# Three-operand low halves in the scan phase, and a split one-pass product for the embedding correction

## The chip, the core and the metric

The kernel runs on one core of a Trainium2 chip. The metric is the device time of one execution in microseconds; three runs of the kernel before took 4,922.88, 4,924.0 and 4,931.89 us. PE is the matmul engine (PEld its weight load), DVE the vector engine, ACT the scalar engine, POOL GpSimd, SP the engine whose queue issues most transfers.

## The reference, cut to what matters

One layer on 8 sequences of 512 tokens, width 1,024, all in float32.

```python
base  = orig_W[ids_in]                                 # gather, 8000 x 1024
delta = ((trainable_W @ A_w.T + A_b) @ B_w.T + B_b)    # 64 rows of 1024
h = base + where(token is one of the 64 ids, delta[its index], 0)
# a state-space block on layernorm(h): D = 2048 channels, N = 16 states
u, gate = split(layernorm(h) @ W_in.T)
u = silu(causal_conv(u, 4 taps) + conv_b)
dt, B, C = rmsnorm of the three parts of u @ Wx.T
delta = softplus(dt @ Wdt.T + dt_bias)
state = exp(delta * A) * state + delta * u * B         # over 512 steps
y = (sum over N of state * C + u * D_param) * silu(gate)
h = h + y @ W_out.T
# a gated low-rank layer on layernorm(h): top 16 of 64 experts, rank 8
h = h + (z * gate) @ B_w.T * 2
```

## The kernel before, in words

The program has four phases, one after the other, each with its own buffers; every engine has its own list of instructions, written out by hand, and semaphores tie the lists together. Nothing reorders them.

**Precise products.** Where float32 accuracy is wanted in one pass of PE, a matrix is split in two: a high half, its value rounded to the type F32R, and a low half, the difference. Three one-pass products (high x high, low x high, high x low) then stand for one float32 product. ACT writes the high half (a copy into an F32R tile), DVE the low half (a subtraction). A matmul of plain F32 tiles runs as two passes instead.

**The first phase** (`first_phase`, names that begin with emb) walks over 32 tiles of 128 tokens. For tile i, DVE compares the 128 token ids with the 64 trainable ids (`mask`, L407 and L410): `hit` is a 0/1 matrix, 64 ids by 128 tokens. PE multiplies it with the table of 64 correction rows (`correct`, L272), which gives the correction of each token in PSUM (`p_tab`, one buffer). DVE adds it to the gathered embedding rows (`token`, L439), takes mean and variance, and normalises (`norm`, L453). PE turns the tile (`turn`, L282), ACT copies it to the high half (`high`, L338) and, for the first 8 tiles, to a plain copy (L341), DVE subtracts the low half (L484). In step t, PE does the correction of tile t+3, a half projection, the turning of tile t+1, and in some steps a second half projection and a small product; DVE does the masks of tile t+3, the sum and statistics of tile t+2, the norm of tile t+1, the three taps of a finished column, and the low half of tile t. From step 4 to step 29, 36 half projections (`project`, L292, four plain F32 matmuls each) make 18 columns of the convolution's input ahead of the scan phase; ACT applies the first tap (L349), DVE the other three (L460). The gathers are issued by POOL, all other transfers by SP. Before the loop the table is made: PE multiplies the small factors (L257, L262), DVE masks repeated ids (L418 to L427) and writes the table (L430). Every engine waits for all 13 constants (`consts`) first.

**The scan phase** (`mamba_phase`, ssm) runs 128 steps, 16 blocks of 128 channels in each of 8 sequences. A step has 8 groups of 128x1024: ACT makes the decay, POOL the input (L826), DVE runs the scan (L1177) and for six of the groups the product with C (L1187), POOL that of the other two (L833), PE sums over the states by transposed products (L891) and projects a block of the next sequence. In the first sequence each step also splits the weights of a block: two parts of 128x1024, high half by ACT (L1083), low half by DVE (`low_w`, L1209, 32 in all): one between the groups 3 and 4, one behind group 7. Once per further sequence the normalised dt is split (`low_dt`, L1204, 7 in all, 64x512).

The **output phase** and the **expert phase** follow; the change touches neither.

Of the kernel before, what the change touches and what calls it, by code (L numbers as in the profile page):

```python
# [7 lines left out]
F32R = mybir.dt.float32r  # L8
I32 = mybir.dt.int32
U32 = mybir.dt.uint32  # L10
ALU = mybir.AluOpType
ACT = mybir.ActivationFunctionType
AX_X = mybir.AxisListType.X

P = 128
BATCH, L = 8, 512
H = 1024
KH = H // P
VOCAB = 8000
N_IDS, INNER = 64, 16  # L20
D, N, R, TAPS = 2048, 16, 64, 4
# [60 lines left out]
def first_phase(nc, io, scr, dt_hl, xln_next):  # L82

    NT, NU = BATCH * TT, DT + 2
    with ExitStack() as ctx:
        m = Mem(nc, ctx, "emb")
        ids_row = m.sb("ids_row", [N_IDS, BATCH * L], I32)
        tok_col = m.sb("tok_col", [P, NT], I32)
        wrap = m.sb("wrap", [P, NT], F32)
        row_f = m.sb("row_f", [P, NT], F32)  # L90
        row_of = m.sb("row_of", [P, NT], U32)
        id_col = m.sb("id_col", [N_IDS, 1], I32)
        id_row = m.sb("id_row", [N_IDS, N_IDS], I32)
        same = m.sb("same", [N_IDS, N_IDS])
        lower = m.sb("lower", [N_IDS, N_IDS])
        first = m.sb("first", [N_IDS, 2])
        tw = m.sb("tw", [P, KH, N_IDS])
        aw = m.sb("aw", [P, KH, INNER])
        ab = m.sb("ab", [INNER, 1])
        bw = m.sb("bw", [INNER + 1, H])  # L100
        hid = m.sb("hid", [INNER + 1, N_IDS])
        table = m.sb("table", [N_IDS, H])
        ident = m.sb("ident", [P, P])
        diff = m.sb("diff", [N_IDS, 2, P], I32)
        hit = m.sb("hit", [N_IDS, 2, P])
        row = m.sb("row", [P, TT, 1], U32)
        gather = m.sb("base", [P, TT, H])
        h0 = m.sb("h0", [P, 2, H])
# [16 lines left out]
        xn = m.sb("xn", [XP, L])  # L125
# [3 lines left out]
        p_tab = m.ps("p_tab", [P, H])  # L129
# [6 lines left out]
        chain = m.sem("chain")  # L136


        table_ok = m.sem("table_ok")
        hid_ok = m.sem("hid_ok")  # L140
        wdt_ok = m.sem("wdt_ok")
        norm_ok = m.sem("norm_ok")
# [20 lines left out]
        x_mm = m.sem("x_mm")  # L163
        u_st = m.sems("u_st", 2)
        block = ctx.enter_context(nc.Block())
        N_CONST = 13


        begin, last = TT, NT - 3
# [12 lines left out]
        @block.sync  # L182
        def _(sp):
            for dst, src in (
                (ids_row[:], io["tok_row"].partition_broadcast(N_IDS).rearrange("p a n -> p (a n)")),
                (id_row[:], io["ids_row"].partition_broadcast(N_IDS).rearrange("p a n -> p (a n)")),
                (tok_col[:], io["tok_col"]), (id_col[:], io["ids_col"]), (lower[:], io["lower"]),
                (tw[:], io["tw"]), (aw[:], io["aw"]), (ab[:], io["ab"]),
                (bw[0:INNER, :], io["bw"]), (bw[INNER:INNER + 1, :], io["bb"]), (ident[:], io["ident"]),
                (rms_w[:], io["rms_w"]), (rms_mean[:], io["rms_mean"]),  # L190
            ):
                sp.dma_start(dst, src).then_inc(consts, 16)
            for s in range(2):
                sp.sem_inc(h0_st[s], 16)
                sp.sem_inc(x_st[s], 16)
                sp.sem_inc(u_st[s], 16)

            def store_h0(i):
                sp.wait_ge(h0_ok, i + 1)
                sp.dma_start(one(scr["h0"], i), h0[:, i % 2]).then_inc(h0_st[i % 2], 16)  # L200

            def load_wu(j):
                if j >= 3:
                    sp.wait_ge(u_mm, j - 2)
                sp.dma_start(wu[:, j % 3], one(io["wpack"], j % DT)[:, 0:KH * P]).then_inc(wu_ld[j % 3], 16)

            def store_u(j):
                sp.wait_ge(un_ok, j + 1)
                sp.dma_start(one(scr["u"], j), u_new[:, j % 2]).then_inc(u_st[j % 2], 16)

            for i in range(2):
                store_h0(i)
            sp.dma_start(wx[:], io["wpack"][:, :, WU:WU + XC].rearrange("d p n -> p d n")).then_inc(wx_ld, 16)
            sp.dma_start(wdt_f[:], io["wpack"][:, 0:R + 1, WU + XC:WP].rearrange("d r n -> r d n")).then_inc(wx_ld, 16)
            for t in range(STEPS):
                if t + 2 < NT:
                    store_h0(t + 2)
                if t < NT:
                    sp.wait_ge(lo_ok, t + 1)
                    sp.dma_start(one(scr["xln"], t).rearrange("p e k n -> p (e k n)"),  # L220
                                 xhl[:, t % 2].bitcast(F32).rearrange("p e h -> p (e h)")).then_inc(x_st[t % 2], 16)
                if t < 3:
                    load_wu(t)
                for j in made_in(t - 1):
                    if j + 3 < NU:
                        load_wu(j + 3)
                    store_u(j)
                if t in range(NT - TT, NT):
                    v = t - (NT - TT)
                    for s in range(2):  # L230
                        sp.wait_ge(x_st[s], 16 * (TT + 1))
                    sp.dma_start(xln_next[:, v].bitcast(F32), one(scr["xln"], TT + v)).then_inc(wx_ld, 16)
                if t == WDT_AT + 1:
                    sp.wait_ge(wdt_ok, 2)
                    sp.dma_start(scr["wdt"].rearrange("d r e n -> r d e n"), wdt[:].bitcast(F32)).then_inc(wdt_ok, 16)
            sp.wait_ge(norm_ok, PRODUCT)
            sp.dma_start(one(scr["bc"], 0), xn[R:XP, :]).then_inc(wdt_ok, 16)
            for s in range(2):
                sp.wait_ge(h0_st[s], 16 * (NT // 2 + 1))
                sp.wait_ge(x_st[s], 16 * (NT // 2 + 1))  # L240
                sp.wait_ge(u_st[s], 16 * (NU // 2 + 1))
            sp.wait_ge(wdt_ok, 34)
            sp.wait_ge(wx_ld, 32 + 16 * TT)
# [10 lines left out]
        def _(pe):  # L254
            pe.wait_ge(consts, 16 * N_CONST)
            for k in range(KH):
                mm = pe.matmul(p_tab[0:INNER, 0:N_IDS], aw[:, k, :], tw[:, k, :],  # L257
                               start=(k == 0), stop=(k == KH - 1))
            mm.then_inc(table_ok, 1)
            pe.wait_ge(hid_ok, 2)  # L260
            for c in range(2):
                mm = pe.matmul(p_tab[0:N_IDS, 512 * c:512 * c + 512], hid[:, :], bw[:, 512 * c:512 * c + 512],  # L262
                               start=True, stop=True)
            mm.then_inc(table_ok, 1)
            pe.wait_ge(table_ok, 3)

            def correct(i):
                pe.wait_ge(hit_ok, i + 1)
                if i:
                    pe.wait_ge(h0_ok, i)  # L270
                for c in range(2):
                    mm = pe.matmul(p_tab[:, 512 * c:512 * c + 512], hit[:, i % 2, :],  # L272
                                   table[:, 512 * c:512 * c + 512], start=True, stop=True)
                mm.then_inc(tab_mm, 1)

            def turn(i):
# [47 lines left out]
        def _(act):  # L324
            act.wait_ge(table_ok, 1)
            act.wait_ge(hid_ok, 1)
            nc.scalar.activation(hid[0:INNER, :], p_tab[0:INNER, 0:N_IDS], ACT.Identity,
                                 bias=ab[:, 0:1]).then_inc(hid_ok, 1)
            act.wait_ge(chain, 1)

            def deviation(i):
                act.wait_ge(mv_ok, i + 1)
# [53 lines left out]
        def _(dve):  # L386
# [16 lines left out]
            def mask(i):  # L403
                s, link = i % 2, next(links)
                if i >= 2:
                    dve.wait_ge(tab_mm, i - 1)
                dve.tensor_tensor(diff[:, s], ids_row[:, P * i:P * i + P],  # L407
                                  id_col[:, 0:1].to_broadcast([N_IDS, P]), ALU.bitwise_xor).then_inc(chain, 1)
                dve.wait_ge(chain, link)
                dve.tensor_scalar(hit[:, s], diff[:, s], 0, None, ALU.is_equal).then_inc(hit_ok, 1)  # L410

# [3 lines left out]
            for i in range(TT):  # L415
                find_row(i)

            dve.tensor_tensor(id_row[:], id_row[:], id_col[:, 0:1].to_broadcast([N_IDS, N_IDS]),  # L418
                              ALU.bitwise_xor).then_inc(chain, 1)
            dve.wait_ge(chain, 5)  # L420
            dve.tensor_scalar(same[:], id_row[:], 0, None, ALU.is_equal).then_inc(chain, 1)
# [5 lines left out]
            dve.tensor_scalar(first[:, 1:2], first[:, 0:1], -1.0, 1.0, ALU.mult, ALU.add).then_inc(chain, 1)  # L427
            dve.wait_ge(chain, 9)
            dve.wait_ge(table_ok, 2)
            dve.tensor_scalar(table[:], p_tab[0:N_IDS, :], first[:, 1:2], None, ALU.mult).then_inc(table_ok, 1)  # L430

            def token(i):
                s = i % 2
# [36 lines left out]
            for t in range(STEPS):  # L470
# [14 lines left out]
                if t == WDT_AT:  # L485
# [4 lines left out]
                                     op0=ALU.mult, op1=ALU.mult).then_inc(norm_ok, 1)  # L490
# [5 lines left out]
def mamba_phase(nc, io, scr, dt_hl, xln):  # L496
# [9 lines left out]
    with ExitStack() as ctx:  # L506
        m = Mem(nc, ctx, "ssm")
        w = m.sb("w", [P, 2, 2, WU], F32R)
# [650 lines left out]
        def _(dve):  # L1159
# [41 lines left out]
            def low_dt(b):  # L1201
                dve.wait_ge(norm_ok, link(b, PRODUCT))
                dve.wait_ge(norm_ok, link(b, HIGH))
                dve.tensor_tensor(dt_hl[0:R, 1], xn[0:R, :], dt_hl[0:R, 0], ALU.subtract).then_inc(norm_ok, 1)  # L1204

            def low_w(s, ps, part):
                dve.wait_ge(whi_ok, 2 * (2 * ps + s) + part + 1)
                at = slice(KH * P * part, KH * P * (part + 1))
                dve.tensor_tensor(w[:, s, 1, at], raw_w[:], w[:, s, 0, at], ALU.subtract).then_inc(wlo_ok, 1)  # L1209

            def step(s, ps, b, nxt=False, close=False, last_x=False, norm=False, make_u=True, split=False, turn=False):
                q = 2 * ps + s
# [631 lines left out]
```

## Time and profile before

| | |
|---|---|
| median of three runs | 4,924.0 us |
| profiled execution | 4,935.52 us, its span 4,933.7 us |
| first phase | 0 to about 300 us |
| scan phase | 302 to about 3,600 us, its first sequence 310 to 783 us |
| output and expert phase | the rest |
| busy share of the span | PE 91%, DVE 82%, POOL 65%, ACT 55% |
| mean granted clock of PE | 0.967 |

Shares over the whole span mix four phases with different limits, so they are read by stretch. PE's busy time is modelled: a PE that stands at 100% may still be waiting a little inside its pipeline. The profiled execution is one of several, and 11.5 us longer than the median.

### The profile page before, as it was taken

How to read it: one execution, taken by the hardware profiler on the slowest of the kernel's cores; microseconds unless marked ns; L12 is line 12 of the kernel's file. 1: busy time of each engine (PE TensorE's matmuls, PEld its weight loads, DVE VectorE, ACT ScalarE, POOL GpSimd, SP SyncE). 2: the span in 40 equal slices, each digit the busy share in tenths (PEclk: the TensorE clock that was granted, in tenths of full speed). 3: DMA queues.
4: the chain of work that ended last, by engine and by line, in shares of the span. 5: the costliest groups of instructions: out<-in, count | busy, mean ns of one | idle time of the engine just before them, and what ended most of it. 6: DMA issues, size and time to landing. Idle time of an engine off the chain costs nothing. (4 is left out here: it accounts for less than half of the span.)

```text
span 4933.7 us, 70433 instructions
## 1 busy us (share of the span) xinstructions
PE 4511.8 (91%) x22732; PEld 3487.7 (71%) x22732; DVE 4060.6 (82%) x3218; ACT 2701.6 (55%) x4809; POOL 3216.2 (65%) x1444
## 2 busy tenths in 40 slices
PE   8968888999999999999999999987676999998999
PEld 3446666777777777777777777766564888887998
DVE  6869999999999999999999999999995333334554
ACT  3456676777777677777677777765553111111111
POOL 1148888999999899899999999999992000000000
PEclk9989999999999999999999999998888999998999
DMA  8974446335444543643453364363345545552221
GB/s 272 323 283 138 153 157 248 143 136 211 158 143 144 217 143 129 233 144 135 167 203 140 130 236 143 132 223 138 132 139 186 147 139 148 146 142 92 77 85 68
DMA packets 375304, 804.50 MB, mean 163 GB/s; under 512 B 63243, under 2 KB 205227, under 8 KB 353612
## 3 DMA queue, kind: packets, MB, share of 16 engines
q1 hardware_dynamic: 365964, 769.40, 45.5%
q0 software_dynamic: 4608, 16.78, 1.1%
q10 hardware_dynamic: 4608, 16.78, 0.8%
q8 instruction: 64, 1.05, 0.1%
q14 instruction: 60, 0.49, 0.0%
HBM read 583.16 MB, written 219.69 MB: 163 GB/s over the span
## 5 line engine op out<-in xcount | busy, mean ns | idle before, releaser
L826 POOL TENSOR_TENSOR ssm_db<-ssm_du,ssm_b_all 128x1024 f32<-128x1024 f32 x1024 | 2420.1, 2396 | 55.9 <-DVE ssm_da L1177 23.6
L1177 DVE TENSOR_TENSOR_SCAN ssm_da<-ssm_da,ssm_db 128x1024 f32<-128x1024 f32 x768 | 1753.6, 2283 | 30.3 <-ACT ssm_da L1030 26.1
L872 PE MATMUL ssm_p_in<-xln_in,ssm_w 128*128 128x512 f32 x5712 | 1470.9, 410 | 38.8 <-ACT ssm_u_new L1054 38.6
L1030 ACT ACTIVATE ssm_da<-ssm_delta,ssm_par 128x511 f32<-128x511 f32 x2048 | 1328.1, 680 | 0.2 <-issue 0.2
L872 PEld LDWEIGHTS ssm_p_in<-xln_in,ssm_w 128*128 128x128 f32 x5712 | 1080.1, 193 | 310.9 <-issue 83.6
L891 PE MATMUL ssm_p_y<-ssm_ident,ssm_h 128*128 128x128 f32 x8192 | 1071.9, 282 | 176.6 <-POOL ssm_h L833 173.5
L891 PEld LDWEIGHTS ssm_p_y<-ssm_ident,ssm_h 128*128 128x128 f32 x8192 | 968.7, 146 | 341.4 <-POOL ssm_h L833 225.4
L1187 DVE TENSOR_TENSOR ssm_h<-ssm_da,ssm_c_all 128x1024 f32<-128x1024 f32 x768 | 940.3, 1224 | 35.0 <-PE ssm_p_y L891 8.8
L1337 PE MATMUL out_p_o<-out_wo_hl,out_y_hl 128*128 128x512 f32 x3072 | 701.5, 391 | 33.2 <-DVE out_wo_hl L1408 23.3
L833 POOL TENSOR_TENSOR ssm_h<-ssm_h,ssm_c_all 128x1024 f32<-128x1024 f32 x256 | 618.3, 2415 | 166.3 <-DVE ssm_h L1177 166.3
L1337 PEld LDWEIGHTS out_p_o<-out_wo_hl,out_y_hl 128*128 128x128 f32 x3072 | 578.4, 188 | 156.8 <-issue 32.4
L1177 DVE TENSOR_TENSOR_SCAN ssm_h<-ssm_da,ssm_db 128x1024 f32<-128x1024 f32 x256 | 583.2, 2278 | 0.3 <-PE ssm_p_y L891 0.3
L1028 ACT COPY ssm_da<-ssm_reset 128x2 f32<-128x2 f32 x1024 | 168.2, 164 | 709.0 <-DVE ssm_h L1187 564.5
L929 PE MATMUL ssm_p_in<-ssm_u_raw,ssm_taps 128*128 128x512 f32 x880 | 399.0, 596 | 0.0
L1395 DVE TENSOR_TENSOR out_h<-out_h,out_p_o 128x1024 f32<-128x1024 f32 x32 | 39.1, 1221 | 358.0 <-PE out_p_o L1337 358.0
L1347 ACT ACTIVATE out_g<-out_g 128x2048 f32<-128x2048 f32 x32 | 61.3, 1917 | 461.8 <-DVE out_h L1395 450.4
L929 PEld LDWEIGHTS ssm_p_in<-ssm_u_raw,ssm_taps 128*128 128x128 f32 x880 | 158.8, 190 | 160.5 <-issue 159.9
L1538 PE MATMUL ffn_p_z<-ffn_wz_hl,ffn_x_hl 128*128 128x320 f32 (+1 forms) x1536 | 215.6, 301 | 5.9 <-DVE ffn_x_hl L1686 5.9
L840 POOL TENSOR_TENSOR ssm_du<-ssm_delta,ssm_u 128x512 f32<-128x512 f32 x128 | 164.0, 1281 | 77.6 <-DVE ssm_delta L1193 77.6
L1538 PEld LDWEIGHTS ffn_p_z<-ffn_wz_hl,ffn_x_hl 128*128 128x128 f32 x1536 | 209.7, 192 | 6.7 <-DVE ffn_x_hl L1686 6.7
L916 PE MATMUL ssm_p_dt<-dt_hl,ssm_wdt 65*128 65x512 f32 x384 | 122.2, 429 | 90.3 <-DMA ssm_par<-in_par 33.4
L1060 ACT COPY ssm_yt<-ssm_p_y 128x512 f32<-128x512 f32 x128 | 74.9, 585 | 218.0 <-PE ssm_p_y L891 218.0
(150 smaller groups left out, 3460.2 us busy)
## 6 DMA issues: line engine op xcount, KB each, us to landing
ssm_w<-w_scratch SPq DMA_DIRECT2D x112, 2048.0 KB, 8.1
xln_scratch<-emb_xhl SPq DMA_DIRECT2D x32, 1024.0 KB, 5.6
ssm_u<-u_scratch SPq DMA_DIRECT2D x128, 256.0 KB, 2.9
ssm_b_all<-bc_scratch SPq DMA_DIRECT2D x64, 512.0 KB, 7.3
ssm_c_all<-bc_scratch SPq DMA_DIRECT2D x64, 512.0 KB, 10.2
ssm_taps<-in_taps SPq DMA_DIRECT2D x128, 256.0 KB, 8.3
w_scratch<-ssm_w SPq DMA_DIRECT2D x16, 2048.0 KB, 8.7
y_scratch<-ssm_y SPq DMA_DIRECT2D x128, 256.0 KB, 3.1
```

The source lines that it names most:

```text
L826: pool.tensor_tensor(db[:, j % DR], du[:, s:s + 1, :].to_broadcast([P, G, L]), b_all[:, G * j:G * j + G, :], ALU.mult).then_inc(db_ok, 1)
L833: pool.tensor_tensor(h[:, j % HR], h[:, j % HR], c_all[:, G * j:G * j + G, :], ALU.mult).then_inc(hc_pool, 1)
L840: pool.tensor_tensor(du[:, s], delta[:, s], u[:, s], ALU.mult).then_inc(du_ok, 1)
L872: mm = pe.matmul(bank[:].rearrange("p (t n) -> p t n", t=TT), w[:, s, a, at:at + P], xln[:, :, c, k, :], start=(k == 0 and n_ == 0), stop= ...
L891: mm = pe.matmul(p_y[:, at], h[:, j % HR, n_, at], ident[:], is_transpose=True, start=(j == 0 and n_ == 0 and t == 0), stop=(j == NG - 1 a ...
L929: mm = pe.matmul(p_in[:], taps[:, s, k, :], u_raw[:, TAPS - 1 - k:TAPS - 1 - k + L], start=(k == 0), stop=(k == TAPS - 1))
L1028: nc.scalar.copy(da[:, j % 2, :, 0:1], reset[:])
L1030: a = nc.scalar.activation(da[:, j % 2, n_, 1:L], delta[:, s, 1:L], ACT.Exp, scale=par[:, s, G * j + n_:G * j + n_ + 1])
L1177: dve.tensor_tensor_scan(at.rearrange("p n l -> p (n l)"), da[:, j % 2].rearrange("p n l -> p (n l)"), db[:, j % DR].rearrange("p n l -> p ...
L1187: dve.tensor_tensor(h[:, j % HR], da[:, j % 2], c_all[:, G * j:G * j + G, :], ALU.mult).then_inc(hc_ok, 1)
L1337: mm = pe.matmul(p_o[s][:, 512 * c:512 * c + 512], ys[s][:, a, k, :], wo_hl[:, e, k, 512 * c:512 * c + 512], start=(k == 0 and n_ == 0), s ...
L1538: mm = pe.matmul(p_z[:, c, 0:at.stop - at.start], x_hl[:, a, k, :], wz_hl[:, e, k, at], start=(k == 0 and n_ == 0), stop=(k == KH - 1 and ...
```

## The change

Two edits that have nothing to do with each other.

The correction: the tiles of the id comparison get 128 partitions instead of 64, the ids twice. The table is made for both halves of the partitions (the small product's weights `hid` are written twice, so that its result stands in 128 rows), ACT copies it into an F32R tile `table_hl`, and DVE overwrites the lower 64 rows with the difference. `hit` is of type F32R and holds each 0/1 row twice. So one product over 128 rows adds high and low half. The two matmuls of a correction have the same shape of result as before, and take F32R tiles where they took F32.

The low halves of the scan phase: `tensor_tensor` with subtract becomes `scalar_tensor_tensor`, which multiplies the first tensor with 1.0 before it subtracts the second. Tiles, waits and places in the lists are the same.

```diff
-        ids_row = m.sb("ids_row", [N_IDS, BATCH * L], I32)
+        ids_row = m.sb("ids_row", [2 * N_IDS, BATCH * L], I32)
...
-        hid = m.sb("hid", [INNER + 1, N_IDS])
-        table = m.sb("table", [N_IDS, H])
+        hid = m.sb("hid", [INNER + 1, 2, N_IDS])
+
+        table = m.sb("table", [2 * N_IDS, H])
+        table_hl = m.sb("table_hl", [2 * N_IDS, H], F32R)
...
-        hit = m.sb("hit", [N_IDS, 2, P])
+        hit = m.sb("hit", [2 * N_IDS, 2, P], F32R)
...
-        N_CONST = 13
+        N_CONST = 15
...
-                (ids_row[:], io["tok_row"].partition_broadcast(N_IDS).rearrange("p a n -> p (a n)")),
+                (ids_row[:], io["tok_row"].partition_broadcast(2 * N_IDS).rearrange("p a n -> p (a n)")),
...
+                (id_col[0:N_IDS, :], io["ids_col"]), (id_col[N_IDS:, :], io["ids_col"]),
+                (lower[0:N_IDS, :], io["lower"]), (lower[N_IDS:, :], io["lower"]),
...
             for c in range(2):
-                mm = pe.matmul(p_tab[0:N_IDS, 512 * c:512 * c + 512], hid[:, :], bw[:, 512 * c:512 * c + 512],
+                mm = pe.matmul(p_tab[:, 512 * c:512 * c + 512], hid[:].rearrange("r e n -> r (e n)"),
+                               bw[:, 512 * c:512 * c + 512],
                                start=True, stop=True)
             mm.then_inc(table_ok, 1)
-            pe.wait_ge(table_ok, 3)
+            pe.wait_ge(table_ok, 5)
...
                     mm = pe.matmul(p_tab[:, 512 * c:512 * c + 512], hit[:, i % 2, :],
-                                   table[:, 512 * c:512 * c + 512], start=True, stop=True)
+                                   table_hl[:, 512 * c:512 * c + 512], start=True, stop=True)
...
-            nc.scalar.activation(hid[0:INNER, :], p_tab[0:INNER, 0:N_IDS], ACT.Identity,
-                                 bias=ab[:, 0:1]).then_inc(hid_ok, 1)
+            for e in range(2):
+                nc.scalar.activation(hid[0:INNER, e, :], p_tab[0:INNER, 0:N_IDS], ACT.Identity,
+                                     bias=ab[:, 0:1]).then_inc(hid_ok, 1)
             act.wait_ge(chain, 1)
+            act.wait_ge(table_ok, 3)
+            nc.scalar.copy(table_hl[:], table[:]).then_inc(table_ok, 1)
...
-            dve.tensor_scalar(table[:], p_tab[0:N_IDS, :], first[:, 1:2], None, ALU.mult).then_inc(table_ok, 1)
+            dve.tensor_scalar(table[:], p_tab[:, :], first[:, 1:2], None, ALU.mult).then_inc(table_ok, 1)
+            dve.wait_ge(table_ok, 4)
+            dve.tensor_tensor(table_hl[N_IDS:, :], table[N_IDS:, :], table_hl[N_IDS:, :], ALU.subtract).then_inc(table_ok, 1)
...
-                dve.tensor_tensor(dt_hl[0:R, 1], xn[0:R, :], dt_hl[0:R, 0], ALU.subtract).then_inc(norm_ok, 1)
+                dve.scalar_tensor_tensor(dt_hl[0:R, 1], xn[0:R, :], 1.0, dt_hl[0:R, 0],
+                                         op0=ALU.mult, op1=ALU.subtract).then_inc(norm_ok, 1)
...
-                dve.tensor_tensor(w[:, s, 1, at], raw_w[:], w[:, s, 0, at], ALU.subtract).then_inc(wlo_ok, 1)
+                dve.scalar_tensor_tensor(w[:, s, 1, at], raw_w[:], 1.0, w[:, s, 0, at],
+                                         op0=ALU.mult, op1=ALU.subtract).then_inc(wlo_ok, 1)
```

## Rows read from the trace of the kernel before

**Rows 1.** Busy tenths of the page, 40 slices of 123 us each.
```profile
DVE  6869999999999999999999999999995333334554
```
**Rows 2.** Waits of DVE, 320 to 3,560 us: line, releaser, us in total, times, longest.
```profile
DVE ssm_da L1177 <- ACT ssm_da L1030: 26.1, 9, 5.9
```
**Rows 3.** Busy by stretch: us; PE, PEld, DVE, ACT, POOL; clock, DMA share, GB/s.
```profile
310.00:783.00 473.00, 400.47 (x1987) 302.62 (x1988) 461.14 (x262) 316.01 (x571) 409.38 (x172) 0.93 0.51 174
```
**Rows 4.** Busy by stretch, the main part of the first phase.
```profile
64.00:277.00 213.00, 212.63 (x618) 95.95 (x617) 169.54 (x299) 103.61 (x125) 21.73 (x23) 1.00 0.87 310
```
**Rows 5.** Waits of DVE in the same stretch.
```profile
DVE emb_conv L460 <- ACT emb_conv L349: 24.4, 16, 5.0
DVE emb_h L439 <- PE emb_p_tab L272: 3.9, 2, 2.3
DVE emb_xhl L484 <- ACT emb_xf L341: 2.7, 2, 1.4
DVE emb_h L439 <- DMA h_scratch<-emb_h: 2.6, 2, 1.5
DVE emb_xhl L484 <- ACT emb_xhl L338: 2.3, 6, 0.4
```
**Rows 6.** Timeline of PE: start us, us, engine, line, operation; correction, half projection, last turning.
```profile
165.82 1.98 PE L272 MATMUL emb_p_tab<-emb_table,emb_hit 64*128 64x512 f32 x4
167.73 3.70 PE L292 MATMUL emb_p_u<-emb_xf,emb_wu 128*128 128x512 f32 x8
...
272.29 1.04 PE L282 MATMUL emb_p_tr<-emb_ident,emb_xln 128*128 128x128 f32 x8
```
**Rows 7.** Timeline of DVE: three taps, and the first copy of two tiles.
```profile
159.46 2.31 DVE L460 SCALAR_TENSOR_TENSOR emb_conv<-emb_p_u,emb_wx,emb_conv 128x511 f32<-128x511 f32 x3 [4.01 <-ACT emb_conv L349]
...
162.83 0.14 DVE L413 COPY emb_row<-emb_row_of 128x1 uint32<-128x1 uint32 x1
...
168.59 0.14 DVE L413 COPY emb_row<-emb_row_of 128x1 uint32<-128x1 uint32 x1
```
**Rows 8.** Timeline of the start: first correction, two token sums, first projection.
```profile
19.22 3.75 PE L272 MATMUL emb_p_tab<-emb_table,emb_hit 64*128 64x512 f32 x4 [1.99 <-DVE emb_hit L410]
...
23.06 1.22 DVE L439 TENSOR_TENSOR emb_h<-emb_base,emb_p_tab 128x1024 f32<-128x1024 f32 x1 [3.54 <-PE emb_p_tab L272]
...
28.27 1.22 DVE L439 TENSOR_TENSOR emb_h<-emb_base,emb_p_tab 128x1024 f32<-128x1024 f32 x1 [2.02 <-PE emb_p_tab L272]
...
65.66 5.05 PE L292 MATMUL emb_p_u<-emb_xf,emb_wu 128*128 128x512 f32 x8
```
**Rows 9.** DMA rate from 2 to 12 us, in 40 slices of 0.25 us.
```profile
GB/s 0 66 852 131 0 655 328 66 0 0 655 328 66 0 0 655 328 66 0 0 43 145 216 221 172 229 332 423 213 125 69 14 0 0 0 0 0 0 0 0
```
**Rows 10.** Timeline of PE in the scan phase: 24 one-pass matmuls in a row.
```profile
918.86 6.05 PE L872 MATMUL ssm_p_in<-xln_in,ssm_w 128*128 128x512 f32 x24
```
**Rows 11.** Busy by stretch, ahead of the first projection.
```profile
36.00:64.00 28.00, 23.86 (x51) 11.46 (x50) 21.89 (x44) 9.12 (x14) 3.74 (x4) 1.00 1.01 358
```
**Rows 12.** ACT's copies into F32R: ns min/median/max.
```profile
L1083 ACT CAST ssm_w<-ssm_raw_w x32: 1029/1037/1056, 308.8 to 784.9; 128x1024 fp32r<-128x1024 f32 x32
```
**Rows 13.** The low halves by line: duration in ns, min/median/max, first and last start.
```profile
L1209 DVE TENSOR_TENSOR ssm_w<-ssm_raw_w,ssm_w x32: 1199/1519/7209, 310.0 to 790.6; 128x1024 fp32r<-128x1024 f32 x32
...
L1204 DVE TENSOR_TENSOR dt_hl<-ssm_xn,dt_hl x7: 857/1834/1852, 783.2 to 3302.4; 64x512 fp32r<-64x512 f32 x7
```
**Rows 14.** Sum of the 32 weight halves over three stretches, 310 to 800 us.
```profile
sum 490.00, DVE 72.89; mean DVE 24.30
```
**Rows 15.** Timeline of DVE: a scan and two low halves.
```profile
479.31 2.28 DVE L1177 TENSOR_TENSOR_SCAN ssm_h<-ssm_da,ssm_db 128x1024 f32<-128x1024 f32 x1
481.50 7.19 DVE L1209 TENSOR_TENSOR ssm_w<-ssm_raw_w,ssm_w 128x1024 fp32r<-128x1024 f32 x1
...
501.80 1.20 DVE L1209 TENSOR_TENSOR ssm_w<-ssm_raw_w,ssm_w 128x1024 fp32r<-128x1024 f32 x1
```
**Rows 16.** Timeline of POOL beside the first of them.
```profile
473.55 11.75 POOL L826 TENSOR_TENSOR ssm_db<-ssm_du,ssm_b_all 128x1024 f32<-128x1024 f32 x5
```

More of the change, by code:

```diff
@@ L91, in first_phase @@
         row_of = m.sb("row_of", [P, NT], U32)
[L92 to L96, printed above, removed]
+        id_col = m.sb("id_col", [2 * N_IDS, 1], I32)
+        id_row = m.sb("id_row", [2 * N_IDS, N_IDS], I32)
+        same = m.sb("same", [2 * N_IDS, N_IDS])
+        lower = m.sb("lower", [2 * N_IDS, N_IDS])
+        first = m.sb("first", [2 * N_IDS, 2])
         tw = m.sb("tw", [P, KH, N_IDS])
@@ L100, in first_phase @@
         bw = m.sb("bw", [INNER + 1, H])
-        hid = m.sb("hid", [INNER + 1, N_IDS])
-        table = m.sb("table", [N_IDS, H])
+        hid = m.sb("hid", [INNER + 1, 2, N_IDS])
+        table = m.sb("table", [2 * N_IDS, H])
+        table_hl = m.sb("table_hl", [2 * N_IDS, H], F32R)
         ident = m.sb("ident", [P, P])
-        diff = m.sb("diff", [N_IDS, 2, P], I32)
-        hit = m.sb("hit", [N_IDS, 2, P])
+        diff = m.sb("diff", [2 * N_IDS, 2, P], I32)
+        hit = m.sb("hit", [2 * N_IDS, 2, P], F32R)
         row = m.sb("row", [P, TT, 1], U32)
@@ L184, in _ @@
             for dst, src in (
-                (ids_row[:], io["tok_row"].partition_broadcast(N_IDS).rearrange("p a n -> p (a n)")),
-                (id_row[:], io["ids_row"].partition_broadcast(N_IDS).rearrange("p a n -> p (a n)")),
-                (tok_col[:], io["tok_col"]), (id_col[:], io["ids_col"]), (lower[:], io["lower"]),
+                (ids_row[:], io["tok_row"].partition_broadcast(2 * N_IDS).rearrange("p a n -> p (a n)")),
+                (id_row[:], io["ids_row"].partition_broadcast(2 * N_IDS).rearrange("p a n -> p (a n)")),
+                (tok_col[:], io["tok_col"]),
+                (id_col[0:N_IDS, :], io["ids_col"]), (id_col[N_IDS:, :], io["ids_col"]),
+                (lower[0:N_IDS, :], io["lower"]), (lower[N_IDS:, :], io["lower"]),
                 (tw[:], io["tw"]), (aw[:], io["aw"]), (ab[:], io["ab"]),
@@ L259, in _ @@
             mm.then_inc(table_ok, 1)
-            pe.wait_ge(hid_ok, 2)
+            pe.wait_ge(hid_ok, 3)
             for c in range(2):
-                mm = pe.matmul(p_tab[0:N_IDS, 512 * c:512 * c + 512], hid[:, :], bw[:, 512 * c:512 * c + 512],
+                mm = pe.matmul(p_tab[:, 512 * c:512 * c + 512], hid[:].rearrange("r e n -> r (e n)"),
+                               bw[:, 512 * c:512 * c + 512],
                                start=True, stop=True)
             mm.then_inc(table_ok, 1)
-            pe.wait_ge(table_ok, 3)
+            pe.wait_ge(table_ok, 5)
             def correct(i):
@@ L407, in mask @@
                 dve.tensor_tensor(diff[:, s], ids_row[:, P * i:P * i + P],
-                                  id_col[:, 0:1].to_broadcast([N_IDS, P]), ALU.bitwise_xor).then_inc(chain, 1)
+                                  id_col[:, 0:1].to_broadcast([2 * N_IDS, P]), ALU.bitwise_xor).then_inc(chain, 1)
                 dve.wait_ge(chain, link)
@@ L416, in _ @@
                 find_row(i)
-            dve.tensor_tensor(id_row[:], id_row[:], id_col[:, 0:1].to_broadcast([N_IDS, N_IDS]),
+            dve.tensor_tensor(id_row[:], id_row[:], id_col[:, 0:1].to_broadcast([2 * N_IDS, N_IDS]),
                               ALU.bitwise_xor).then_inc(chain, 1)
```

## The prediction

> **What bounds the kernel now.** I read the tenths of the page first: DVE stands at 9 from slice 4 to slice 30 [rows 1]. That is the scan phase, 310 to about 3,600 us, and the grouped waits of DVE in it [rows 2] come to little: the largest is 26.1 us in 3,240 us. So there every microsecond that DVE works longer or shorter is a microsecond of the end. In its first image (310 to 783 us) DVE is busy 461.14 of 473 us, while PE has 72 us and POOL 64 us to spare [rows 3]; this is the stretch that holds the 32 low halves of the projection weights.
>
> The first phase (0 to 300 us) is another matter. From 64 to 277 us PE is busy 212.63 of 213 us, DVE 169.54, and the DMA share is 0.87 at 310 GB/s [rows 4]. DVE's waits there [rows 5] are mostly for ScalarE's first tap, which itself follows PE's projection: 24.4 us; 3.9 us more are for the correction itself. PE is the limit of this stretch, DVE the next, the DMA engines close behind.
>
> **The correction on PE.** Before 66 us and after it the same four passes take 3.75 us [rows 8] and 1.98 us [rows 6]: PE is at its lower clock level (1.2 GHz) in the one and at the upper (2.4 GHz) in the other, by these durations. At the upper one a correction holds PE from 165.82 to 167.73, 1.91 us [rows 6]. The changed one has two matmuls of one pass. Its price is in the scan phase: 24 one-pass 128x512 matmuls of F32R in 6.05 us, 0.25 each [rows 10], so 0.5 us, and about 1 us at the lower level. That takes 1.4 us from PE per tile, 25 times from the first projection on: 35 us of PE time, not of the end, since DVE becomes late next.
>
> DVE's own time per tile: from one row copy (162.83) to the next (168.59) 5.76 us without the taps of a column [rows 7], of which 0.4 us was a wait; taken as 5.35 busy. The three taps of a column add 2.31 us [rows 7]. The stretch has 26 tiles (4 to 29) and 18 columns, and one split of the delta weights, of the size of one tap group: 26 x 5.35 + 19 x 2.31 = 183 us, plus the 5.0 us that DVE waits for ScalarE's own copies [rows 5], 188 us. PE without the 35 us stands below that. Before, the stretch ran from 65.66 [rows 8] to the turning of the last of these tiles at 272.29 [rows 6], 206.6 us. So at most 18.5 us go. The DMA engines moved 310 GB/s here, and 358 GB/s at share 1.01 in the stretch from 36 to 64 us [rows 11], which I take as about their most; 206.6 us of traffic would fit into 206.6 x 310/358 = 179 us, so they are no bound on average, but with 95% of their most in use (310/358 x 206.6/188) the 2.6 us that DVE already waits for a store [rows 5] will grow. I allow 3 us: 15.5 us saved. Bounds: nothing, if the transfers queue up and eat it all; 28 us, if PE's floor alone decided (24.4 + 3.9 us of waits gone).
>
> **The correction's start.** The token ids go to 128 partitions, not 64. The DMA rates show the 1,024 KB of today as four bursts of a quarter MB, one per 1.25 us, up to 6.5 us [rows 9]; twice as much is 5 us more, everything behind it queues, and the first matmul waits for all constants. Then the table is copied by ScalarE (128x1024 into F32R: 1.04 us, [rows 12]) and its low half subtracted on DVE (1.2 us, [rows 13], the fastest of that size), where the first correction waited for the table alone: 2.4 us with the semaphores between. A second small activation on ScalarE is lost in the rounding. Together 7.5 us later.
> Against that stand the slow corrections that DVE waits for before the first projection. The first takes 3.75 us [rows 8], now 1. The second token came 5.21 us after the first (23.06 to 28.27) though DVE has only 3.2 us of work between: 2 us go; at the third about 1. The last correction ahead of the first projection gives 2.8 again. That is 8.5 us back. The tiles between run at DVE's and ScalarE's pace and stay. Net -1 us.
> One thing is lost: between 36 and 64 us PE was busy 23.86 of 28 us [rows 11], before the clock rose at 66 us, inside the first projection half (5.05 us, [rows 8]). With corrections of 1 us PE does less ahead of that half, and the rise may come some us later in it. That half takes 3.7 us at the upper level [rows 6]; at half speed as much again at most. I take +2 us (0 to 3.7).
>
> First phase: -15.5 - 1 + 2 = -14.5; I take -15 us, with bounds 0 and -27.
>
> **The low halves.** The 32 weight halves took 72.89 us on DVE [rows 14], 2.28 each: the fastest 1.199, the slowest 7.209 [rows 13]. The difference is waiting inside the instruction. The one at 481.50 took 7.19 us [rows 15] while POOL ran five products in a row from 473.55 to 485.3 [rows 16] and had more behind them; the one at 501.80 took 1.20 [rows 15]. Excess over 1.2 us: 72.89 - 32 x 1.2 = 34.5 us, all of it in DVE's chain. The 7 small low halves of dt (median 1.834, [rows 13]) hold some 12 us together, of which half could go.
> The changed instruction computes the same from the same two SBUF tensors, with a multiplication by 1.0 more. No row shows a three-operand instruction with both tensors in SBUF. Bounds by the nearest rows: 1.2 us if it runs at one element a cycle and does not wait; 2.28 us if it takes two cycles an element, as the scan at 479.31 seems to do over its 1,024 elements [rows 15]; and on top of either the waits of today. The two middle cases have one answer: at one cycle with today's waits, 2.28 us on average, nothing changes; at two cycles without waits, 32 x 2.28 = 73 us against 72.89. I take 0, because the nearest row is the same subtraction of the same tensors, and price the corners as rivals.
>
> The trace shows the waiting beside POOL, 7.19 against 1.20 us [rows 15, 16]. The Trainium skill (SBUF — State Buffer, section Who interferes with whom) says that a DVE instruction with two SBUF inputs contends with a GpSimd instruction that reads SBUF, whatever the instruction; the trace agrees for the two-operand form. By that rule this edit brings 0. A second rule of the Trainium skill speaks against the change: Vector Engine (DVE) Microarchitecture Reference, section Points that are easy to get wrong, says that a scalar-tensor-tensor with two SBUF sources that aren't bf16 runs at half throughput. No run here shows it; by it the sum would be 0 without the waits, and the slower rival below with them.
>
> **The sum.** The profiled execution took 4,935.5 us (span 4,933.7), 11.5 us above the median of 4,924.0. 4,935.5 - 15 + 0 = 4,920.5 on its own scale; from the median 4,909.
>
> **The rivals.**
> No waiting and one cycle an element. For: the excess of 34.5 us is real, and POOL and PE have room in that stretch [rows 3]. Against: the second tensor must come from SBUF as before. Then 34.5 + 7 x 0.9 = 41 us go besides the 15: 4,868 us. 20%.
> Two cycles and the waits kept, the slower side. Place: the 39 subtractions in DVE's chain. Price: 32 x (2.28 - 1.2) + 7 x 0.55 = 38 us more than today, less the 15: 4,947 us. It decides against the change as soon as the mean of a weight half is above 2.28 + 15/32 = 2.75 us. For: DVE's scan shows that such rates exist [rows 15]. Against: the two-tensor subtraction runs at one cycle. 12%.
> The first phase gives nothing back, because the DMA engines, at share 0.87 already [rows 4], queue up, or the 7.5 us at the start aren't made good: 4,921 us. For: 310 of 358 GB/s used. Against: DVE waited only 2.6 us for a transfer [rows 5]. 10%.
>
> **How the numbers follow.** Forecast 4,909 us: 58%, with its own range 4,898 to 4,918. Differences within 0.2% (10 us) can't be told from none here. Faster by more: the forecast's cases except those with under 10 us (51 of 58), and the first rival (20): 0.71. Within: 7 + 9 + 1 = 0.17. Slower: the two-cycle rival and little else: 0.12. The range that holds 8 of 10 goes from the first rival to the third, 4,864 to 4,922, and leaves out the slower rival.
>
> **What would show it.** Right: corrections of two matmuls of 0.25 us; PE with gaps between 64 and 277 us, and DVE's waits for the first tap mostly gone; the first correction at about 27 us instead of 19; the scan phase starting 15 us earlier; low halves between 1.2 and 7 us, mean near 2.3, and the step of the first image as long as before. Wrong: low halves all at 1.2 us (first rival), all well above 2.3 (slower rival), or DVE waiting for stores and gathers in the first phase (third).

## The result, and the profile after

The changed kernel takes 4,900.3 us (median of 5 runs, 4,897.2 to 4,903.5), the kernel before 4,922.9 in the same comparison: ratio 0.9952, interval 0.9938 to 0.9966. That is 22.6 us less. The forecast was 4,909, its own range 4,898 to 4,918.

The profiled executions lie further apart: the span falls from 4,933.7 to 4,901.7 us, by 32.0. To see where, both spans are cut at the same points of the program: the first correction, the first projection, the last turning among tiles 4 to 29 ([rows 6, 8] before), the first issue of the scan phase, and the first small low half of dt ([rows 13] before). Two more rows of before, the first matmul and the first issue of the scan phase:

```profile
11.28 1.89 PE L257 MATMUL emb_p_tab<-emb_tw,emb_aw 128*16 128x64 f32 x16 [11.28 <-DMA emb_rms_mean<-in_rms_mean]
...
302.45 0.35 SPq L627 DMA_DIRECT2D ssm_ident<-in_ident  x1
```

After, from the timeline of PE and SP's queue:

```profile
11.62 1.89 PE L261 MATMUL emb_p_tab<-emb_tw,emb_aw 128*16 128x64 f32 x16 [11.62 <-DMA emb_rms_mean<-in_rms_mean]
...
22.40 1.19 PE L277 MATMUL emb_p_tab<-emb_table_hl,emb_hit 128*128 128x512 f32 x2 [4.52 <-DVE emb_hit L418]
...
60.31 3.69 PE L297 MATMUL emb_p_u<-emb_xf,emb_wu 128*128 128x512 f32 x8
...
250.22 1.06 PE L287 MATMUL emb_p_tr<-emb_ident,emb_xln 128*128 128x128 f32 x8 [0.51 <-issue]
...
280.73 0.35 SPq L637 DMA_DIRECT2D ssm_ident<-in_ident  x1
```

| stretch | before | after | difference |
|---|---|---|---|
| start to first correction | 19.22 | 22.40 | +3.2 |
| to first projection | 46.44 | 37.91 | -8.5 |
| to last turning of tiles 4 to 29 | 206.63 | 189.91 | -16.7 |
| to the scan phase's first issue | 30.16 | 30.51 | +0.3 |
| to the first low half of dt | 480.7 | 471.8 | -8.9 |
| to the end of the span | 4,150.5 | 4,149.2 | -1.4 |

So 21.7 us are the first phase. In the main part of it PE is no longer always busy, and DVE is nearly as busy as PE; by stretch (us; PE, PEld, DVE, ACT, POOL; clock, DMA share, GB/s):

```profile
61.00:254.00 193.00, 172.56 (x564) 86.77 (x564) 170.08 (x299) 102.08 (x124) 21.60 (x23) 1.00 0.94 340
```

Beside [rows 4], PE now stands for 20 of 193 us where it had 0.4 of 213, and the DMA rate rose from 310 to 340 GB/s since the same bytes go in less time. DVE's waits in it, 61 to 250 us:

```profile
DVE emb_conv L470 <- ACT emb_conv L357: 9.4, 16, 1.4
DVE emb_h L449 <- DMA h_scratch<-emb_h: 2.8, 2, 1.5
DVE emb_xhl L494 <- ACT emb_xf L349: 2.7, 2, 1.4
DVE emb_xhl L494 <- ACT emb_xhl L346: 2.3, 6, 0.4
DVE emb_wdt L497 <- ACT emb_wdt L381: 0.5, 1, 0.5
```

The wait for the first tap fell from 24.4 to 9.4 us, that for the correction is gone from the list, and that for the store did not grow ([rows 5] has 2.6).

The low halves, in the view by line (ns, min/median/max, first and last start):

```profile
L1220 DVE SCALAR_TENSOR_TENSOR ssm_w<-ssm_raw_w,ssm_w x32: 1199/1468/7170, 288.7 to 760.0; 128x1024 fp32r<-128x1024 f32 x32
...
L1214 DVE SCALAR_TENSOR_TENSOR dt_hl<-ssm_xn,dt_hl x7: 853/1833/1877, 752.5 to 3271.1; 64x512 fp32r<-64x512 f32 x7
```

and the sum of the 32 of the weights over three stretches, 285 to 800 us:

```profile
sum 515.00, DVE 63.26; mean DVE 21.09
```

Against [rows 13] the form made no difference to the fastest, the median or the longest. The sum is 9.6 us below [rows 14], about the 8.9 us of the table: this execution has one wait of 7 us, the one before has three. Whether the form did that is for the experiments.

### The profile page after: what moved, and what is told of

Same layout as the page of the kernel before. It is cut to its first block and busy times, and to the rows that moved or that the text cites. A ratio compares the mean times of both kernels' runs of the same rounds, so it can differ in the third digit from the quotient of the medians.

```text
span 4901.7 us, 70310 instructions
## 1 busy us (share of the span) xinstructions
PE 4457.1 (91%) x22668; PEld 3478.3 (71%) x22668; DVE 4052.3 (83%) x3219; ACT 2702.4 (55%) x4811; POOL 3218.7 (66%) x1444
```

## The experiments

The theory: the correction gives the whole gain; it made DVE the engine that sets the pace of tiles 4 to 29; the three-operand form runs at the rate of the two-operand form and waits as it did, for GpSimd's products, in DVE's chain. The rivals: the form brings part of the gain; the DMA queue, at share 0.94, sets the pace of the tiles.

### The low halves alone

The kernel before, with this edit and no other:

```diff
-                dve.tensor_tensor(w[:, s, 1, at], raw_w[:], w[:, s, 0, at], ALU.subtract).then_inc(wlo_ok, 1)
+                dve.scalar_tensor_tensor(w[:, s, 1, at], raw_w[:], 1.0, w[:, s, 0, at],
+                                         op0=ALU.mult, op1=ALU.subtract).then_inc(wlo_ok, 1)
```
(and the same for dt)

> The kernel before with the three-operand low halves alone (32 of the weights, 7 of dt). Theory: the form changes nothing, neither its rate nor its waiting beside POOL, and the 32 pieces still spread from 1.2 us over 2.5 to 7.2; the time stays at 4,923 us, within 5. Rival: the sum of the 32 pieces, which fell from 72.9 to 63.3 us between the two profiles, fell because of the form; then this kernel takes 4,913 us, and no piece or one waits 7 us.

Measured: 4,924.4 us (11 runs), the kernel before beside it 4,923.8; ratio 1.0, interval 0.9991 to 1.0009. So the form alone is worth 0 us, within 4.4. No low half of its profile waits 7 us, which the rival had named as its sign; but no low half of the next kernel, which has the two-operand form, does so either (both rows stand below).

### The correction alone

The kernel before with the first-phase part of the change, the low halves left as two-operand subtractions.

```diff
-                                   table[:, 512 * c:512 * c + 512], start=True, stop=True)
+                                   table_hl[:, 512 * c:512 * c + 512], start=True, stop=True)
```
(with all that makes `table_hl`, as in the change)

> The kernel before with the split correction alone, the low halves as they were. Theory: the whole gain is here, 4,900 us, within 5, and the scan phase begins at about 281 us instead of 302. Rival (the low halves have part in it): 4,910 us.

Measured: 4,905.4 us (4,901.6 to 4,912.0, 6 runs); ratio 0.9965, interval 0.9953 to 0.9977, which overlaps the changed kernel's. Its scan phase starts at 280.88 us. The low halves of the two experiments by line, one form each; first of the three-operand form alone:

```profile
L1210 DVE SCALAR_TENSOR_TENSOR ssm_w<-ssm_raw_w,ssm_w x32: 1198/1494/2840, 310.5 to 776.6; 128x1024 fp32r<-128x1024 f32 x32
```

and of the correction alone, with two-operand low halves:

```profile
L1219 DVE TENSOR_TENSOR ssm_w<-ssm_raw_w,ssm_w x32: 1198/1522/2864, 288.6 to 756.1; 128x1024 fp32r<-128x1024 f32 x32
```

Same rate, same sum (58.59 us of the one form, 58.75 of the other), and in these two executions no 7-us wait in either. The time by itself does not decide: 4,905.4 lies between the theory's 4,900, just outside its range of 5 us, and the rival's 4,910, and the profiled execution was the fastest of the six; what the slower ones did is not recorded. The run with the form alone and the trace decide: the scan phase starts as early as in the changed kernel (280.73). So the correction is the gain, and no gain of the form shows. The fall of the sum from 72.89 to 63.26 us was not the form but the execution: the changed kernel run again (below) had 58.58.

### The second operand of the low halves out of SBUF

The changed kernel with 31 of its 32 weight halves reading their second operand from PSUM; the values are zero, so the low parts of these weights are left out. Each of them also waits for the PSUM tile to be written by ACT, which no low half did.

```diff
-                dve.scalar_tensor_tensor(w[:, s, 1, at], raw_w[:], 1.0, w[:, s, 0, at],
-                                         op0=ALU.mult, op1=ALU.subtract).then_inc(wlo_ok, 1)
...
+                    dve.wait_ge(da_ok, da_at)
+                    dve.scalar_tensor_tensor(w[:, s, 1, at], raw_w[:], 0.0, da[:, 0].rearrange("p n l -> p (n l)"),
+                                             op0=ALU.mult, op1=ALU.mult).then_inc(wlo_ok, 1)
```

> The changed kernel, but the second operand of 31 weight low halves is a PSUM tile instead of the high half in SBUF, and the factor is 0.0, so that the low half of the weights is zero: the low x high part of the products of the first sequences is left out in value, not in instructions. Theory: the waits inside the low halves come from the second SBUF operand and stand in DVE's chain; all 31 then take 1.2 us, their sum falls from 63 to about 39 us, and the time to 4,870 to 4,878 us. Rival: the waits hide other work that DVE would wait for anyway (POOL's products, PE's sums); then the pieces shrink as well, but the time stays above 4,893 us.

Measured: 4,882.2 us (4,880.8 to 4,882.7), ratio 0.9915, interval 0.9902 to 0.9929. The 31 by line:

```profile
L1225 DVE SCALAR_TENSOR_TENSOR ssm_w<-ssm_raw_w,ssm_da x31: 1193/1194/1220, 307.9 to 737.1; 128x1024 fp32r<-128x1024 f32 x31
```

None of them waits inside itself. Their sum is 37.1 us; with the one left as it was (1.23 us) it is 38.3, which is 20 to 25 us below 58.6 and 63.3, and 18 us come off the time: the waits do stand in DVE's chain. It was 4 us short of what the theory expected, which had been reckoned from the 63.3 of one execution; the rival, that the waits hide other waiting, wanted over 4,893. The small low halves of dt, left with two SBUF tensors, kept their median of 1.83 us.

The Trainium skill (SBUF — State Buffer, section Who interferes with whom) says that a DVE instruction with at most one SBUF input does not contend with GpSimd outside some modes, and one with two does where GpSimd reads SBUF. This run agrees on both: 1.193 to 1.220 us at all 31, against 1.199 to 7.17 in the changed kernel, for the three-operand form too.

### The masks left out

The changed kernel without the two comparisons of token ids per tile, from tile 4 on; later corrections use old masks.

```diff
+                if i < 4:
...
+                else:
+                    dve.sem_inc(chain, 1)
+                    dve.wait_ge(chain, link)
+                    dve.sem_inc(hit_ok, 1)
```

> The changed kernel without the id comparisons of the tiles from 4 on (two DVE instructions each, 0.58 us together; the later tiles are corrected with the comparisons of tiles 2 and 3, so their values are not the reference's). Theory: after the change DVE bounds the first phase, so 28 x 0.58 = 16 us of DVE work bring 10 to 16 us: 4,884 to 4,890 us. Rival: the DMA engines, at share 0.94, bound it: at most 3 us, 4,897 to 4,900 us.

Measured: 4,891.8 us (4,889.6 to 4,897.2), ratio 0.9937, interval 0.9924 to 0.9951; scan phase at 270.84, 9.9 us earlier. The theory's 4,884 to 4,890 was missed by 2 us, the rival's 4,897 to 4,900 by 5. In the stretch from the first projection to the last turning the changed kernel makes 24 masks, so 24 x 0.567 = 13.6 us (281 and 286 ns each) were taken from DVE there, of which the stretch gave back 7.4 (189.9 to 182.5). DVE's waits, 61 to 250 us, took up most of the rest:

```profile
DVE emb_conv L475 <- ACT emb_conv L357: 12.9, 17, 2.0
DVE emb_h L454 <- DMA h_scratch<-emb_h: 5.1, 2, 3.5
```

So DVE's work is a limit of this stretch, but not alone: as it shrinks, DVE waits longer for the first tap, which follows PE's projection, and for the store.

### Less to load

The changed kernel with the first phase's projection weights loaded for 3 of 18 columns.

```diff
-                sp.dma_start(wu[:, j % 3], one(io["wpack"], j % DT)[:, 0:KH * P]).then_inc(wu_ld[j % 3], 16)
+                if j < 3:
+                    sp.dma_start(wu[:, j % 3], one(io["wpack"], j % DT)[:, 0:KH * P]).then_inc(wu_ld[j % 3], 16)
+                else:
+                    sp.sem_inc(wu_ld[j % 3], 16)
```

> The first phase's projection weights are loaded for the first 3 of its 18 columns alone, so some 15 x 512 KB, 7.9 MB, less is moved, most of it while tiles 4 to 29 run; later columns multiply by stale weights, so the values are not the reference's, but every instruction on the engines stays. In the changed kernel the DMA engines are busy .94 of that stretch and VectorE 172.56 of 193.00 us. Theory (VectorE sets the rate of the tiles now, the queue has room): the scan phase's first load starts within 3 us of 280.7, the time stays at 4,897 to 4,903 us. Rival (the DMA queue sets the rate, the shorter corrections only let it run fuller): at the stretch's 340 to 367 GB/s 7.9 MB are 21 to 23 us of queue, some half of which would come back, so the start of the scan phase is at 265 to 271 and the time 4,885 to 4,890 us.

### One comparison instead of two

The changed kernel with the mask as a single instruction.

```diff
-                dve.tensor_tensor(diff[:, s], ids_row[:, P * i:P * i + P],
-                                   id_col[:, 0:1].to_broadcast([2 * N_IDS, P]), ALU.bitwise_xor).then_inc(chain, 1)
-                dve.wait_ge(chain, link)
-                dve.tensor_scalar(hit[:, s], diff[:, s], 0, None, ALU.is_equal).then_inc(hit_ok, 1)
+                dve.tensor_tensor(hit[:, s], ids_row[:, P * i:P * i + P],
+                                   id_col[:, 0:1].to_broadcast([2 * N_IDS, P]), ALU.is_equal).then_inc(hit_ok, 1)
```

> The comparison of the token ids with the id column is one instruction of VectorE (is equal, on the two inputs) in place of two (exclusive or, then is equal to zero), 32 times; nothing else changes, and the ids are whole numbers small enough to compare alike. Each of the two takes some 0.3 us and the second also waits for the first; the kernel with both left out from tile 4 on came 9.9 us earlier to the scan phase. Theory (VectorE sets the rate of the tiles): half or somewhat more of that, the start of the scan phase at 272 to 276 us and the time 4,891 to 4,896 us. Rival (the DMA queue sets the rate): 4,897 to 4,903 us, as the changed kernel.

### The changed kernel again

> The changed kernel once more, unaltered, beside the two others on the same chip. Every theory: 4,897 to 4,903 us. What is looked at is the sum of the 32 low halves of the weights in its profiled execution, 63.3 us in the first: if the 7-us waits come and go between executions, it lies anywhere from 58 to 73 us, and the stretch from the start of the scan phase to the first small low half moves with it, while the first phase's end stays within 2 us of 280.7.

Measured, the last three side by side (the kernel before took 4,925.7 us there):

| kernel | us, lowest to highest | ratio, interval | scan phase starts | first projection to last turning | sum of the 32 low halves |
|---|---|---|---|---|---|
| less to load | 4,899.5, 4,897.1 to 4,904.1 | 0.9950, 0.9937 to 0.9964 | 276.88 | 186.9 | 58.8 |
| one comparison | 4,896.2, 4,893.8 to 4,906.5 | 0.9940, 0.9927 to 0.9954 | 275.01 | 186.7 | 68.7 |
| changed kernel again | 4,899.8, 4,896.8 to 4,901.6 | 0.9949, 0.9935 to 0.9963 | 279.28 | 189.6 | 58.6 |

Less to load: the stretch of [rows 4], now from 61 to 254 us, fell from 340 GB/s to

```profile
61.00:254.00 193.00, 174.38 (x574) 87.86 (x573) 171.56 (x302) 104.30 (x126) 21.54 (x23) 1.00 0.84 304
```

that is, by 193 x 36 GB/s = 6.9 MB, 20 us of queue at 340 GB/s. The tiles gave back 2.7 us of it against the run beside it, 3.0 against the first, and the time did not move measurably. The scan phase's start, expected within 3 us of 280.7, is 3.9 before it and 2.4 before its neighbour. DVE's wait for the store, 2.8 us before this edit, is gone. The queue costs these tiles about 3 us; it does not set their pace.

One comparison: 24 x 0.286 = 6.9 us less of DVE, 2.9 to 3.2 us less in the stretch, 4.3 to 5.7 at the scan phase's start with what it saves ahead of the first projection. That is somewhat under half, as against half with the masks left out. By the median it is the fastest of the kernels that compute everything, by 3.6 us; its interval overlaps the changed kernel's, so the gain is read from the trace rather than from the time. Its profiled execution was also its slowest run, and shows why:

```profile
L1218 DVE SCALAR_TENSOR_TENSOR ssm_w<-ssm_raw_w,ssm_w x32: 1198/1524/7185, 283.0 to 759.5; 128x1024 fp32r<-128x1024 f32 x32
```

The longest took 7.19 us, and the 32 sum to 68.7. In the changed kernel run again the longest took 2.83 us:

```profile
L1220 DVE SCALAR_TENSOR_TENSOR ssm_w<-ssm_raw_w,ssm_w x32: 1198/1493/2831, 287.2 to 754.4; 128x1024 fp32r<-128x1024 f32 x32
```

Over the profiled executions that have all waits, the sum and the time go together: with a sum of 58.6 to 58.9 (five kernels) the execution lay 0 to 4 us below its kernel's median, with 63.3 it lay 3.1 above, with 68.7 10.3 above, and with the 72.9 of [rows 14] 11.5 above. The trace says it more directly: from the scan phase's first issue to the first low half of dt every one of these eight executions takes its sum and 408 to 409 us more, and the kernel with one SBUF operand its 38.3 and 410.5. So the waits count one for one in DVE's chain, whatever the form, and the zeros and the added wait of that kernel changed little else. Its runs also lie closest together, within 1.9 us, where those of the other kernels spread over 4.8 to 12.9.

## Why the prediction held, and where it missed

The direction and the place were right, and so was the zero for the low halves. The forecast was 9 us too high, of which 7 come from terms of the first phase that were mis-sized, two above all: the ids' broadcast and the clock. Of the largest term, tiles 4 to 29, the size came out by luck: two errors in it cancel.

**Tiles 4 to 29.** -15.5 us was reckoned: 183 us of DVE's own time, 5 for ScalarE's copies, and 3 allowed for transfers. The stretch took 189.9, -16.7; of this 1.4 us are the first projection half, which is the clock's (below), so -15.3 on the reckoning's terms. But the parts were others. The stretch by engine, before and after, and DVE's token sums (L439) and taps (L460) in it before:

```profile
65.66:272.29 206.63, 206.26 (x599) 93.24 (x599) 166.86 (x293) 99.47 (x119) 21.73 (x23) 1.00 0.87 309
...
60.31:250.22 189.91, 169.47 (x551) 85.01 (x550) 167.33 (x297) 100.51 (x122) 21.60 (x23) 1.00 0.94 341
...
65.66:272.29 206.63, 30.20 (x25) 1.00 0.87 309
65.66:272.29 206.63, 38.18 (x51) 1.00 0.87 309
```

DVE works 167 us in it, not 183: the reckoning put 26 tiles and 18 columns into a stretch that holds 25 sums, 24 masks and 17 columns (51 taps). With some 5 us of small gaps that is 11 us too much. And DVE waits 17.7 us, the five waits of the section on the result, where 5 and the 3 were put in: 10 too few. The wait for the first tap was to be mostly gone, and 9.4 us of it stayed. So "DVE becomes late next" is part of the mechanism; the other part is PE's projection, for whose first tap DVE still waits. The mask runs say the same: half or less of what they took from DVE returned. The allowance of 3 us for transfers is what came back when 6.9 MB less were loaded.

**The correction on PE** was put at two times 0.25 us. In PE's timeline it is

```profile
148.94 1.03 PE L277 MATMUL emb_p_tab<-emb_table_hl,emb_hit 128*128 128x512 f32 x2
149.81 3.60 PE L297 MATMUL emb_p_u<-emb_xf,emb_wu 128*128 128x512 f32 x8
...
155.67 0.70 PE L277 MATMUL emb_p_tab<-emb_table_hl,emb_hit 128*128 128x512 f32 x2
156.20 3.59 PE L297 MATMUL emb_p_u<-emb_xf,emb_wu 128*128 128x512 f32 x8
```

0.53 to 0.87 us from its start to the next matmul's. Nothing of this shows in the time, as far as can be seen: PE stands for 20 us of these tiles now.

**The start** was net -1 and came to -5.3. The term that failed is the ids' broadcast to 128 partitions, +5 us: the first matmul, which waits for all constants, went from 11.28 to 11.62, +0.3. The DMA rate from 2 to 14 us, in 40 slices of 0.3 us:

```profile
GB/s 218 0 765 109 765 109 765 109 765 109 710 164 601 273 492 328 69 20 21 38 97 290 420 377 357 160 103 44 5 0 0 0 0 0 0 0 0 0 0 0
```

In [rows 9] a quarter MB came every 1.25 us, four times; here eight come, the first of them from 1.8 us on, one every 0.6 us. The step took the rate of the 64 rows for the queue's rate, where the queue had room: the row itself shows a peak of 852 GB/s and slices of 0. The copy and subtraction of the table, put at 2.4, cost 2.8 (19.22 - 11.28 against 22.40 - 11.62). The corrections ahead of the first projection were put at 8.5 us back and gave 8.5 (46.44 to 37.91).

**The clock**, +2 us, failed in sign. PE did less ahead of the first projection, as said, yet that projection half was nearly all at the upper level (2.4 GHz), 3.69 us against 5.05; the section on the hardware has the rows.

Together: -15.3, -5.3, -1.4, and +0.3 behind the last turning, which is -21.7 where -14.5 was reckoned.

**The low halves** were put at 0, and the run with this edit alone says 0, within 4.4 us. The price of the first rival, no waiting, was read from an execution that was no typical one: the 34.5 us of waiting in [rows 14] are 20 us in most executions, so its 41 us should have been 26, and the run with one SBUF operand, which ends the waits of the weight halves alone, gained 18 on the changed kernel. The mean near 2.3 us that was to stay was such a reading too: it was 1.98 and, in the second execution, 1.83. The hint was there: 4,935.5 us of that execution against a median of 4,924.0, used for scaling the sum but not asked for its cause.

The second rule weighed ahead, that of the Trainium skill (Vector Engine (DVE) Microarchitecture Reference, section Points that are easy to get wrong) on two SBUF sources that are not bf16, is not borne out: such an instruction over 1,024 elements takes 1.198 us at its fastest here, as the two-operand one does. With it falls the slower rival. The third, that the first phase gives nothing, was the one to which the DMA share pointed; the run with less to load shows how little of that share was a limit.

## What to carry to other kernels

When a shorter instruction on one engine hands the limit to the next engine, add up that engine's own chain, and keep the waits for the engine that was the limit in the sum: here 9.4 of 24.4 us of them stayed, and a further cut of DVE's work came back by half or less. Hold such a sum against the busy time of the stretch: [rows 4] has 169.54 us for DVE, and 183 for less than that stretch could not be. Before a term is scaled from one profiled execution, ask what in that execution differs from the median: here 14 us of it were waits that other executions don't have. A rate read from one transfer can be that transfer's and not the queue's, and an idle slice beside it says so.

## What the hardware showed unexpectedly

**Waits of 7 us that come and go.** A low half waits for GpSimd's products of 2.4 us each, sometimes past more than one of them. The one between the groups 3 and 4 and the one behind group 7 differ: in the steady steps one takes 1.20 us, the other about 2.5 and now and then 7.2. Of these long ones the profiled executions have three (before), two (one comparison), one (the changed kernel) or none. The changed kernel's first execution, DVE and POOL:

```profile
650.63 14.09 POOL L836 TENSOR_TENSOR ssm_db<-ssm_du,ssm_b_all 128x1024 f32<-128x1024 f32 x6
664.65 2.38 POOL L843 TENSOR_TENSOR ssm_h<-ssm_h,ssm_c_all 128x1024 f32<-128x1024 f32 x1
672.25 1.26 POOL L850 TENSOR_TENSOR ssm_du<-ssm_delta,ssm_u 128x512 f32<-128x512 f32 x1 [5.22 <-DVE ssm_delta L1203]
...
660.94 7.17 DVE L1220 SCALAR_TENSOR_TENSOR ssm_w<-ssm_raw_w,ssm_w 128x1024 fp32r<-128x1024 f32 x1
```

The same place in its second one, and the low half half a step earlier:

```profile
646.30 1.20 DVE L1220 SCALAR_TENSOR_TENSOR ssm_w<-ssm_raw_w,ssm_w 128x1024 fp32r<-128x1024 f32 x1
...
646.46 3.29 POOL L843 TENSOR_TENSOR ssm_h<-ssm_h,ssm_c_all 128x1024 f32<-128x1024 f32 x1 [2.56 <-DVE ssm_h L1187]
...
649.69 15.05 POOL L836 TENSOR_TENSOR ssm_db<-ssm_du,ssm_b_all 128x1024 f32<-128x1024 f32 x6
...
660.00 2.52 DVE L1220 SCALAR_TENSOR_TENSOR ssm_w<-ssm_raw_w,ssm_w 128x1024 fp32r<-128x1024 f32 x1
```

At 660 us one took 7.17, the other 2.52. The long one ended at 668.1, 1.1 us (about its own work) after POOL's last product, when POOL stood still, itself waiting for DVE; all six long ones of the profiled executions ended 1.07 to 1.09 us after such an end. The short one must have got in between two products, for POOL's six took 15.05 us instead of 14.09. The one at 646.30 began while POOL stood; it did not wait, and POOL's product took 3.29 us instead of 2.4. So in these cases a low half that does not get in early waits until POOL runs out of work; what decides whether it gets in was not found.

**The clock rose earlier after less work.** Turnings of eight matmuls take 1.94 us at the lower level (1.2 GHz) and 1.04 to 1.06 at the upper. The granted clock of the stretches (the column behind POOL's) reads 1.00 in both kernels up to 56 us, so the level is told by the durations there. Before, the turning at 60.09 us still took 1.94, after PE had been busy 6.90 of the 8 us from 50 to 58:

```profile
50.00:58.00 8.00, 6.90 (x15) 3.07 (x13) 5.88 (x11) 3.36 (x6) 0.94 (x1) 1.00 1.02 397
```

After, with long gaps of PE, the first projection half at 60.31 took 3.69 us, the upper level's duration, against 5.05 in [rows 8]:

```profile
50.00:54.00 4.00, 2.95 (x10) 2.07 (x10) 3.90 (x9) 0.00 (x0) 0.94 (x1) 1.00 1.01 400
54.00:56.00 2.00, 0.00 (x0) 0.00 (x0) 0.83 (x2) 1.98 (x3) 0.00 (x0) 1.00 0.96 369
...
58.00:60.00 2.00, 2.00 (x10) 1.71 (x9) 1.97 (x4) 0.00 (x0) 0.73 (x1) 0.50 1.02 412
60.00:62.00 2.00, 2.00 (x6) 1.07 (x5) 1.54 (x4) 1.23 (x3) 0.00 (x0) 0.88 1.06 397
```

The same half took 3.79 in the kernel's second execution, 3.95 to 4.93 in the other five kernels with the split correction (4.93 in that of the correction alone), and 5.44 with the low halves alone. So the change of level moves by a microsecond or so between executions; it was not later than before in any with the split correction, and why is open.
